# A graph attention layer on eight cores: the identity, the sums of a head, the bias and the order of VectorE's work are moved

## The edit

The identity is no longer written to memory and loaded back: VectorE makes the row 0, 1, ..., 127, TensorE turns it to a column, and VectorE compares the two. GpSimd calls its reduction across partitions once at the start. The weights of pass 0 come in two transfers ahead of the second tile of x. Pass 0 has five places for turned tiles. The projections of scores for the first four tiles, not two, are made later together. In pass 0 a tile's reciprocal comes before the low part of the tile before it. Where the next head is of the same pass, both halves of a head's sums are taken at the item where the next head's first values are made. The split of b_out goes to ScalarE and VectorE, the scaling of the own rows to VectorE. A part of the output projection (rows 0 to 127) is put between later units.

```diff
-HT_SLOTS = 3
+HT_SLOTS, HT_SLOTS_0 = 3, 5
...
-FIRST_B = 2
+FIRST_B = 4
+A_FROM = 4
...
+def evicted_behind(v):
+
+    h, b = divmod(v, NB)
+    return h - 1 if b == 0 and h and CHUNK[h] == CHUNK[h - 1] else None
...
-        diag = hid[:].rearrange("p s t d -> p (s t d)")[:, 0:P + 1]
+
+        hTs = [hT[:, s] for s in range(HT_SLOTS)]
+        for part in (prod[:].rearrange("p m j d -> p (m j d)"), hid[:].rearrange("p s t d -> p (s t d)")):
+            hTs.append(part[:, 0:D].bitcast(F16).rearrange("p (x k n) -> p x k n", x=2, k=K))
...
-                def load_w(ks):
-                    for k in ks:
-                        sp.dma_start(w_stage[:, k, :], w_seq[k * P:(k + 1) * P, 0:BCOL[0]]).then_inc(w_loaded[k], 16)
+                def load_w(n):
+                    ks = slice(n * K // 2, (n + 1) * K // 2)
+                    sp.dma_start(w_stage[:, ks, :], w_seq[n * D // 2:(n + 1) * D // 2, 0:BCOL[0]].rearrange("(k p) n -> p k n", p=P)
+                                 ).then_inc(w_loaded[n], 16)
 
                 load_x(0)
-                load_w(range(0, 4))
-                load_x(1)
-                load_w(range(4, K))
-                for t in range(2, 5):
+                load_w(0)
+                load_w(1)
+                for t in range(1, 5):
...
-                pool.memset(diag, 0.0).then_inc(zeroed, 1)
+
+                pool.memset(top[:], 0.0).then_inc(zeroed, 1)
                 pool.wait_ge(zeroed, 1)
-                pool.memset(diag[:, 0:1], 1.0).then_inc(diag_made, 1)
+                pool.partition_all_reduce(top_all[:], top[:], P, RMAX).then_inc(warmed, 1)
                 for s in seqs:
                     pool.memset(s[:, :, :, DH:DC], 1.0).then_inc(ones_made, 1)
                 pool.memset(ones_row[:], X_SCALE).then_inc(ones_row_made, 1)
                     pool.wait_ge(top_made, c + 1)
                     pool.partition_all_reduce(top_all[:, hs], top[:, hs], P, RMAX).then_inc(top_all_made, 1)
 
-                for n in range(ADJ_CHUNKS - 2):
+                for n in range(ADJ_EARLY):
                     make_adj(n)
                 top_of_all(0)
-                for n in range(ADJ_CHUNKS - 2, ADJ_CHUNKS):
+                for n in range(ADJ_EARLY, ADJ_CHUNKS):
                     make_adj(n)
-                for c in range(1, NP - 1):
+                for c in range(1, NP):
                     top_of_all(c)
-
-                def scale_own(t):
-                    pool.wait_ge(own_loaded[t], 16)
-                    pool.tensor_scalar(own[t], own[t], -1.0, 1.0 / Y_UNSCALE, ALU.add, ALU.mult).then_inc(own_made, 1)
-
-                pool.wait_ge(bias_loaded, 16)
-                pool.tensor_scalar(bias_parts[:, 0, :], bias, W_SCALE, None, ALU.mult).then_inc(bias_hi_made, 1)
-                pool.wait_ge(bias_hi_made, 1)
-                pool.tensor_scalar(bias, bias, W_SCALE, None, ALU.mult).then_inc(bias_scaled, 1)
-                pool.wait_ge(bias_scaled, 1)
-                pool.tensor_tensor(bias_parts[:, 1, :], bias, bias_parts[:, 0, :], ALU.subtract).then_inc(bias_made, 1)
-                scale_own(2)
-                scale_own(3)
-                top_of_all(NP - 1)
-                scale_own(0)
-                scale_own(1)
 
...
-                pe.wait_ge(ident_loaded, 16)
+
+                pe.wait_ge(index_made, 8)
+                pe.matmul(xT[:, 0, 0:1], ident[0:1, :], ident[0:1, 1:2], start=True, stop=True).then_inc(column_made, 1)
+                pe.wait_ge(ident_made, 1)
...
                         for k in range(K - 2):
-                            for t in range(2):
-                                project_out(t, k)
+                            project_out(1, k)
                     if u is not None:
                         attend(u)
+
+                        if u == UNITS - 2 * NB - 1:
+                            for k in range(3):
+                                project_out(0, k)
+                        if u == UNITS - NB - 1:
+                            for k in range(3, K - 2):
+                                project_out(0, k)
...
-                    if t >= HT_SLOTS:
-
-                        act.wait_ge(y_done, t - HT_SLOTS + 1)
-                        if t - HT_SLOTS < FIRST_B:
+                    if t >= HT_SLOTS_0:
+
+                        act.wait_ge(y_done, t - HT_SLOTS_0 + 1)
+                        if t - HT_SLOTS_0 < FIRST_B:
                             act.wait_ge(b0_done, 1)
-                        act.wait_ge(hT_stored[t % HT_SLOTS], 16 * (t // HT_SLOTS))
+                        act.wait_ge(hT_stored[t % HT_SLOTS_0], 16 * (t // HT_SLOTS_0))
                     ks = slice(n * K // 2, (n + 1) * K // 2)
-                    act.activation(hT[:, t % HT_SLOTS, 0, ks, :], xT[:, n, :].rearrange("p (k n) -> p k n", n=P), ACT.Relu
...
-                        act.wait_ge(adj_made, ADJ_CHUNKS)
+                        act.wait_ge(adj_made, ADJ_EARLY)
...
-                act.wait_ge(diag_made, 1)
-                act.dma_start(diag_d, diag).then_inc(diag_stored, 16)
                 act.dma_start(a12[:, 0, :], a1.partition_broadcast(P)).then_inc(a12_loaded, 16)
                 act.dma_start(a12[:, 1, :], a2.partition_broadcast(P)).then_inc(a12_loaded, 16)
-                act.wait_ge(diag_stored, 16)
-
-                act.dma_start(ident[:], diag_d.rearrange("a b -> (a b)")[0:P * P].rearrange("(p n) -> p n", n=P)
-                              ).then_inc(ident_loaded, 16)
...
-                before = None
                 for n, (q, u) in enumerate(ITEMS):
-                    if before is not None:
-                        take_low(before, 1)
-                        before = None
                     if n and n % T == 0:
                         powers(n // T - 1)
                     for v in MADE[n]:
                         take_vhi(v)
+                        h = evicted_behind(v)
+                        if h is not None:
+                            take_low(h, 0)
+                            take_low(h, 1)
...
+                    if n == 3 * T + 6:
+                        act.wait_ge(bias_loaded, 16)
+                        act.activation(bias_parts[:, 0, :], bias, ACT.Copy, scale=W_SCALE).then_inc(bias_hi_made, 1)
...
-                    if h is not None:
+                    if h is not None and (h == H - 1 or CHUNK[h] != CHUNK[h + 1]):
                         take_low(h, 0)
-                        before = h
-                take_low(before, 1)
+                        take_low(h, 1)
...
+                dve.memset(ident[:, 0:1], 0.0).then_inc(index_made, 1)
+                for i in range(7):
+                    n = 1 << i
+                    dve.wait_ge(index_made, i + 1)
+                    dve.tensor_scalar(ident[:, n:2 * n], ident[:, 0:n], float(n), None, ALU.add).then_inc(index_made, 1)
+                dve.wait_ge(index_made, 8)
+                dve.wait_ge(column_made, 1)
+                dve.tensor_tensor(ident[:], ident[:], xT[:, 0, 0:1].to_broadcast([P, P]), ALU.is_equal).then_inc(ident_made, 1)
...
-                before = None
+                ended = None
                 for n, (q, u) in enumerate(ITEMS):
-                    if before is not None:
-                        take_sums(before, 1)
-                        if before % 2:
-                            finish(before // 2)
-                        before = None
                     if n and n % T == 0:
                         tops(n // T - 1)
                     elif n > T and n % T == 2:
                         lows(v)
                         if v + 1 < UNITS and v + 1 != NB * H0[CHUNK[(v + 1) // NB]]:
                             products(v + 1)
+                    if ended is not None and ended % 2:
+                        finish(ended // 2)
+                    ended = None
                     if q is not None and q < T:
+                        if q and q + 2 < T:
+                            scale_of(q + 2)
                         if q + 1 < T:
                             for p in range(2):
                                 take_lo(q + 1, p)
                         if q == 0:
                             spread(2)
-                        if q + 2 < T:
-                            scale_of(q + 2)
+                            scale_of(2)
                         if q + 3 < T:
                             spread(q + 3)
-                        if q < 2:
-                            for k in range(q * K // 2, (q + 1) * K // 2):
+                        if 1 <= q < FIRST_B:
+                            for k in range((q - 1) * K // (FIRST_B - 1), q * K // (FIRST_B - 1)):
                                 sum_wa(0, k)
-                    c, k = W_AT.get(n, (0, 0))
-                    if c:
-                        split_lo(c, k)
-                        if c < NP:
-                            sum_wa(c, k)
-                    if n in WA_AT:
-                        take_wa_lo(WA_AT[n])
                     if q is not None:
```

(106 more changed lines are left out.)

## The computation

```python
h = jnp.maximum(_layernorm(x, axis=-1), 0.0)          # x: 4096 x 1024
seq = (h @ W_seq).reshape(N, H, DH)                    # 16 heads of 64
score1 = jnp.einsum('nhd,d->hn', seq, a1)
score2 = jnp.einsum('nhd,d->hn', seq, a2)
scores = jax.nn.leaky_relu(score1[:, :, None] + score2[:, None, :], negative_slope=0.2)
scores = scores + (1.0 - adj)[None, :, :] * -65500.0
attn = jax.nn.softmax(scores, axis=-1)
hidden = jnp.einsum('hij,jhd->ihd', attn, seq).reshape(N, 1024)
out = x + jax.nn.elu(hidden @ W_out + b_out)
```

## The kernel as it stood

| what | value |
|---|---|
| time, median of 3 runs | 798.37 us (795.11 to 799.61) |
| the profiled execution's own time | 801.61 us |
| its span, slowest core (core 2) | 799.6 us |
| spans of the eight cores | 788.3 to 799.6 us |
| TensorE (PE) busy | 709.4 us (89%) |
| VectorE (DVE) busy | 538.8 us (67%) |
| ScalarE (ACT) busy | 524.2 us (66%) |
| GpSimd (POOL) busy | 61.2 us (8%) |
| PE busy, 0 to 24 us | 4.21 us |
| PE busy, 24 to 200 us (the rest of pass 0) | 163.37 us, granted clock 0.81 to 0.84 |
| PE busy, 200 to 240 us (join of pass 0 to 1) | 23.22 us, granted clock 0.66 and 0.74 |
| PE busy, 240 to 690 us | 431.98 us of 450, granted clock 0.95 to 1.00 |
| PE busy, 690 to 770 us | 62.96 us, granted clock 0.91 and 0.87 |

### Its profile

The page is one execution under the profiler, slowest core; times in us unless marked ns, Lnnn a source line. Parts: engine busy times, 40 slices in busy tenths (PEclk is TensorE's granted clock), DMA queues, the critical chain, the costliest instruction groups (busy, mean ns, idle before and its releaser), DMA issues. The chain is left out here.

```text
span 799.6 us, 18971 instructions; the slowest of 8 cores (788.3 to 799.6 us)
## 1 busy us (share of the span) xinstructions
PE 709.4 (89%) x7728; PEld 603.3 (75%) x7728; DVE 538.8 (67%) x1130; ACT 524.2 (66%) x920; POOL 61.2 (8%) x36
## 2 busy tenths in 40 slices
PE   0599999999649999999989999997699999978597
PEld 0467666677449998999879999997699999468563
DVE  2976766665159878684597776538697784759524
ACT  2446566665169888875496877717788984689404
POOL 0002231223120000000000000004010000100000
PEclk9978888888679999999999999999899999998799
DMA  5476887876713333342624243337264553000002
GB/s 175 120 227 213 302 239 249 226 253 223 222 66 100 103 118 105 96 131 96 180 89 143 81 141 113 119 107 249 82 209 150 187 163 128 14 2 2 1 2 106
DMA packets 35064, 110.50 MB, mean 138 GB/s; under 512 B 3857, under 2 KB 8209, under 8 KB 34978
## 3 DMA queue, kind: packets, MB, share of 16 engines
q1 hardware_dynamic: 34402, 109.10, 42.8%
q10 hardware_dynamic: 576, 0.20, 0.1%
HBM read 90.31 MB, written 18.97 MB: 137 GB/s over the span
## 5 line engine op out<-in xcount | busy, mean ns | idle before, releaser
L682 ACT ACTIVATE m<-arow,bs 128x512 int8<-128x512 f32 x512 | 321.5, 707 | 3.5 <-PE acc L570 3.3
L570 PE MATMUL acc<-vals,m 128*128 128x130 f16 x4096 | 252.9, 221 | 17.0 <-DVE acc_sb L969 17.0
L570 PEld LDWEIGHTS acc<-vals,m 128*128 128x128 fp8e4 x4096 | 247.3, 98 | 19.0 <-issue 17.4
L485 PE MATMUL yb<-wy,hT 128*128 128x260 f16 (+1 forms) x512 | 137.4, 268 | 30.6 <-DVE bs L873 24.5
L485 PE MATMUL yb<-wx,hT 128*128 128x260 f16 (+2 forms) x512 | 158.1, 309 | 3.5 <-DVE bs L873 3.5
L486 PE MATMUL yb<-wx,hT 128*128 128x260 f16 (+2 forms) x512 | 157.8, 308 | 0.0
L487 PE MATMUL yb<-wx,hT 128*128 128x260 f16 (+2 forms) x512 | 157.8, 308 | 0.0
L487 PE MATMUL yb<-wy,hT 128*128 128x260 f16 (+1 forms) x512 | 137.0, 268 | 0.0
L486 PE MATMUL yb<-wy,hT 128*128 128x260 f16 (+1 forms) x512 | 136.8, 267 | 0.0
L700 ACT ACTIVATE vals<-prod 128x520 f16<-128x520 f32 x128 | 75.3, 638 | 80.4 <-PE acc L570 48.5
L953 DVE SCALAR_TENSOR_TENSOR vals<-vals,prod 128x520 f16<-128x520 f16 x128 | 86.6, 718 | 24.6 <-ACT vals L700 24.6
(11 more groups left out here) (121 smaller groups left out, 680.5 us busy)
## 6 DMA issues: line engine op xcount, KB each, us to landing
hT<-hT_by_tile SPq DMA_DIRECT2D x96, 512.0 KB, 3.9
hidT<-x SPq DMA_DIRECT2D x32, 512.0 KB, 4.8
hT_by_tile<-hT SPq DMA_DIRECT2D x32, 512.0 KB, 6.8
vals<-adj SPq DMA_DIRECT2D x12, 512.0 KB, 6.0
arow<-a_by_head SPq DMA_DIRECT2D x16, 256.0 KB, 4.1
wst<-w_out SPq DMA_DIRECT2D x8, 512.0 KB, 4.1
wst<-w_seq SPq DMA_DIRECT2D x2, 1024.0 KB, 8.6
hidT<-adj SPq DMA_DIRECT2D x4, 512.0 KB, 8.4
```

The source lines that it names most:

```text
L485: pe.matmul(y, left[:, 0, k, :], hi[:, k, c0:c1], start=k == 0, stop=False)
L570: i = pe.matmul(acc[:, it, m * 2 * DC:(m + 1) * 2 * DC], mask[:, j, it * P:(it + 1) * P], vals[:, u % V_SLOTS, j, m].rearrange("p x d -> p ...
L682: i = act.activation(m1[:, u % M1_SLOTS, j, :].bitcast(I8), arow[:, h % AROW_SLOTS, :], ACT.Sign, bias=bs[:, h, b * BLK + j:b * BLK + j + 1])
```

## Expected

TensorE, busy 709 of 799.6 us, was taken as the bound, so only closing its gaps moves the end. Gains of 17, 5, 5, 3 and 5 us sum to 35: 798 less 35 is 763 us, between 747 and 781.

## On the chip

The edit cost 6.0% of the run time.

| | before | after |
|---|---|---|
| time, median | 796.74 us (792.56 to 799.61, 4 runs) | 845.32 us (840.3 to 847.34, 4 runs) |
| ratio, 95% interval | | 1.0605 (1.0533 to 1.0676): slower |
| profiled spans of the cores | 788.3 to 799.6 us | 828.9 to 842.1 us |
| TensorE (PE) busy, slowest core | 709.4 us | 710.4 us |

The changed kernel takes 48.6 us more. The page of the changed kernel, whose slowest core is core 4: busy time by engine, and the busy tenths of 40 slices of 21 us.

The account below looks back on a forecast made before the run.

Parts of the forecast that it names:

- the heads' sums: Between heads at the end, TensorE's two waits for the sums, 17.0 us, were to shrink: 5 us of gain.
- the other side: Early stops at heads inside passes cost TensorE 3 us at each of 12 heads, end gain vanishes: 804 us; slower 0.03.
- The join, 17 us: Pass 0 to pass 1: both waits gone, about 13 us of idle time back, about 4 more from the clock.
- The start, 5 us: At the start TensorE's 18.0 us wait for the identity goes, leaving the weights: 5 us of gain.
- Pass 0 behind the start, 5 us: Turns of pass 0 wait 9.2 us for normalized tiles; earlier reciprocal and five turned tiles should give 5.
- The bias, 3 us: Pass 3: without GpSimd's bias beside it, a low part of 3.22 us against 1.31 elsewhere shortens; 3 us of gain.
- Behind the last projection, 5 us: At the end, between heads, TensorE's two waits for the sums total 17.0 us; 5 us of gain.

## Review

### Why the prediction was wrong

The prediction was 763 us and faster; the kernel took 845.32 us and was slower than before, by 6%.

**The main cause.** A head's attention is four units of work, and its sums can be taken from PSUM only when TensorE has multiplied the last of them. The change sends ScalarE and VectorE to wait for the ending head at the item of the next head's first values, which is one unit ahead of that head's last unit. Everything behind the sums in the two lists is held meanwhile: ScalarE's comparisons and high parts of values, and behind these VectorE's taking of the projection whose PSUM place TensorE needs. With only the places of the sums put back (the first half at the item of the head's last unit, the second at the next item) the same kernel took 752.35 us, and with the sums taken together but one unit later 751.56 us. With the early sums put into the kernel before, together with a move of the weights' low parts behind the taken projection, it took 886.74 us (from about 799 us). By stages of core 4 the early places cost 33.3, 33.8 and 38.1 us in passes 1, 2 and 3, together 105.2 us over ten head ends (101.5 us in the mean of the eight cores), and give 11.2 us behind the last projection, where no projection waits for VectorE.

**The step that failed** is that of the heads' sums. I wrote that the engines "now stop for the ended head earlier and take up comparisons later", but set this against the gain at the end only and booked 5 us of gain; inside the passes I booked nothing. The stop of 3 us at each of 12 heads was there as the other side, at 3% and with 804 us in all. Measured it is ten heads in passes 1 to 3 and about 10.5 us each (105.2 / 10): 8.3 us in pass 1, 11.3 in pass 2, 12.7 in pass 3. The length of the stop shows what had to be priced. In the mean of these ten heads, ScalarE's idle time before both halves of the sums, and what passes 1 to 3 lose against the same core of the kernel with the old places, are:

| places of the sums | ScalarE's stop per head | passes 1 to 3, loss per head | whole kernel |
|---|---|---|---|
| old places (core 4) | 0.8 us | 0 | 752.35 us |
| together, one unit later than in the change (core 4) | 5.1 us | 0.6 us | 751.56 us |
| early, but ScalarE's comparisons of the item first (core 0) | 7.8 us | 6.7 us | 808.88 us |
| early, the change (core 4) | 13.0 us | 10.5 us | 845.32 us |

The sign could have been worked out. With the old places ScalarE is busy 341.0 of 440 us between 190 and 630 us on core 4, in which 13 heads end; so it has 99 / 13 = 7.6 us of slack per head, an estimate from these rows. A stop of 9 to 17 us at each of ten heads exceeds that. The size does not follow from it: 13.0 less 7.6 is 5.4 us, about half of what was lost. ScalarE's stop is also not the whole price, as the change with only VectorE's sums early, and ScalarE's at the old places, took 820.64 us, 68 us more than with both at the old places. How the 10.5 us divide between the two engines and the clock was not taken apart; the matmuls themselves took 26.7 us longer on core 4 (710.4 against 683.7 us), as the granted clock fell from 0.98 to 0.93 in the mean.

**The join, 17 us: right.** I expected both waits at the join of pass 0 to pass 1 to go, that of GpSimd's first reduction and that for the last adjacency conversions, and the slow clock beside them. With the sums at the old places pass 1 is 17.9 us shorter than before (169.6 against 187.5 us on core 4). Of these 17.5 us are there when the eighth projection of the pass is taken (43.2 us into the pass against 60.7), so they are the join's. TensorE's idle time between 180 and 240 us fell by 13.3 us, from 18.5 to 5.2. In the changed kernel the reduction starts 0.5 us behind the start of VectorE's maximum, where GpSimd had stood 11.51 us before it on core 4 and 11.38 us on core 2.

**The start, 5 us: wrong.** The identity is ready at 3.9 us, but the first projection begins at 23.7 us on core 4 where it began at 20.6 us. The first projection now waits for the second tile of x, which comes behind all the weights. ScalarE has the root for that tile ahead of the first turned tile:

```profile
19.25 0.20 ACT L637 ACTIVATE std<-var 128x1 f32<-128x1 f32 x1 [5.30 <-DVE var L820]
19.36 0.45 ACT L679 ACTIVATE wx<-vals 128x320 f16<-128x320 f32 x1
19.72 1.06 ACT L656 ACTIVATE hT<-xT 128x512 f16<-128x512 f32 x2
```

In the kernel before this root begins at 15.39 us. The first tile had been turned at 13.3 us and stood there till 19.72 us. The term was sized from the wait that vanished and not from the next event in line: 5 us of gain were booked, and on core 4 3.1 us were lost. The cores scatter here: the first projection begins at 19.4 to 23.7 us before (cores 2 and 3 left out) and at 21.9 to 23.9 us in the changed kernel, so the loss is 1.7 us in the mean, and there is no gain.

**Pass 0 behind the start, 5 us: right in direction, too small.** From the first projection to the end of pass 0 core 4 took 167.7 us before (188.4 less 20.6, by unrounded starts) and takes 159.3 us in the changed kernel: 8.4 us less. The other cores took 167.6 to 170.3 us before (2 and 3 left out) and take 153.1 to 159.8 us. Between the 18th and the 24th tile two tiles take 9.1 us there on core 4, against 10.3 to 10.9 us before.

**The bias, 3 us: the row is gone, the size was not isolated.** The low part beside GpSimd's bias took 3.22 us; at the start of pass 3 it now takes 1.31 us. On core 4 of the kernel before three of the operations that VectorE ran beside GpSimd's three took 6.5 us together, where such operations take 3.0 us elsewhere. The Trainium skill, "SBUF — State Buffer", section "SBUF: two separate sides", says that VectorE and GpSimd share a pair of ports by an exclusive lock; both rows agree with it, and so does a pair of low parts of 2.20 us that meets GpSimd's adjacency work at 197.9 us in the changed kernel. Pass 3 with the sums at the old places is 9.8 us shorter than before, pass 2 3.6 us. How much of that is the bias, and how much the new order of VectorE's work in an item, was not tried.

**Behind the last projection, 5 us: right in direction.** The early sums give 11.2 us there, and the rest of the change 3.6 us.

Without the sums, the terms that I booked come to 30 us; the kernel with the sums at the old places is 40.0 us shorter on core 4 and about 46 us by the medians. Only the join came as booked. The start and pass 0 gave 5.0 us on core 4 where 10 were booked (10.2 us in the mean of the cores, 2 and 3 of before left out), passes 2 and 3 gave 13.4 us where 3 were booked, and 3.6 us behind the last projection were in no term. So that 30 lies near 40 is in part luck, errors of both signs, and the one step with the wrong sign decided the result.

### What to carry to other kernels

When work that waits for another engine is moved up in an engine's list, ask what stands behind it: everything there is held until that event, and so is whoever waits for the held work. Compare the stop with the engine's slack per period, not with a busy share: ScalarE was busy 66% of the span before, and that was room for a stop of about 5 us per head (0.6 us lost) and not for one of 8 or 13 us (6.7 and 10.5 us lost). Once the stop was too long, most of it was paid, and not only what exceeded the slack. And where a step helps in one stage and hurts in another, place it by stage: here the early sums gave 11.2 us behind the last projection and took 105.2 us in the passes before. No run had them early behind the last projection alone.

### What the runs showed of the hardware

GpSimd's first reduction across partitions in the kernel before began after 11.38 us (core 2) and 11.51 us (core 4) of idle time with its input there, and after 7.8 to 12.4 us over all eight cores; later ones of the same kernel started at once. With one call at the start of the kernel, the reduction at the join started at once too, even behind twelve conversions. The Trainium skill, "GPSIMD Engine Reference", section "2.1 Instruction dispatch", says that the first call to a freshly loaded kernel pays a load of about 6 us that no instruction shows. The trace agrees that it is paid once and shows as idle time, but here the gap is 11.4 us. An ordinary operation behind a reduction also stood: 6.77 and 7.58 us before the next adjacency conversion (cores 2 and 4), 7.59 us before the scaling of own rows (core 2):

```profile
201.51 0.39 POOL L446 PARTITION_ALL_REDUCE top_all<-top  x1 [11.51 <-issue]
209.47 5.56 POOL L440 TENSOR_SCALAR adjT<-hidT 128x1024 uint8<-128x1024 f32 x2 [7.58 <-issue]
```

These are rows of core 4 of the kernel before. In the changed kernel the adjacency conversion behind the reduction at the join stood too, 9.3 to 14.5 us over the cores, but on core 4 no engine waited for it; why it stood is open. That an early call takes the first wait away is shown by the trace of the changed kernel; the call was not tried alone.
